# A scan-to-experts entry on Trainium2: two chained norms in two interleaved chunks, the first expert products ahead of the router

**Trace summary.** The page is one execution under the profiler, slowest core; times in us unless marked ns, Lnnn a source line. Parts: engine busy times, 40 slices in busy tenths (PEclk is TensorE's granted clock), DMA queues, the critical chain, the costliest instruction groups (busy, mean ns, idle before and its releaser), DMA issues.

```text
span 759.3 us, 16628 instructions; the slowest of 8 cores (756.6 to 759.3 us)
## 1 busy us (share of the span) xinstructions
PE 722.4 (95%) x5919; PEld 529.5 (70%) x5919; DVE 585.6 (77%) x1048; ACT 615.9 (81%) x1186; POOL 442.8 (58%) x275
## 2 busy tenths in 40 slices
PE   8778999997987999999999999999999999999997
PEld 2335777885744677777777777777777777777875
DVE  4995323588888888888888888888888888888653
ACT  5886647786466789999898998999988899989975
POOL 3882021378788776557656676657566676666320
PEclk9999999999999999999999999999999999999999
DMA  6923000003620100012000210013000200000000
GB/s 182 315 79 87 25 0 2 1 1 112 198 80 9 46 12 2 2 57 92 2 2 19 77 57 1 2 57 93 1 1 2 86 2 1 2 1 2 1 3 18
DMA packets 13766, 32.85 MB, mean 43 GB/s; under 512 B 3068, under 2 KB 5724, under 8 KB 12148
## 3 DMA queue, kind: packets, MB, share of 16 engines
q1 hardware_dynamic: 13684, 31.79, 13.0%
HBM read 27.26 MB, written 4.52 MB: 42 GB/s over the span
## 4 chain that ended last, share of the span: by engine, by line
PE 79%; POOL 5%; DVE 3%; issue 2%; ACT 2%; POOLq 0%; DVEq 0%; ACTq 0%
PE banks L1920 15%; PE banks L1655 13%; PE banks L1807 8%; PE banks L1898 8%; PE banks L1750 7%; PE banks L1989 6%; PE banks L523 4%; PE banks L545 4%; POOL tap_acc L868 4%; PE banks L1883 3%; PE banks L2020 3%; PE banks L1950 1%; PE banks L1731 1%; PE banks L1958 1%; DVE conv_prod L833 1%
## 5 line engine op out<-in xcount | busy, mean ns | idle before, releaser
L1708 POOL TENSOR_TENSOR qk_rot<-qk_rot,rot_b 128x1024 f32<-128x1024 f32 x60 | 142.1, 2369 | 0.1
L1863 POOL TENSOR_TENSOR prob<-prob,row_inv 128x1024 f32<-128x1024 f32 x29 | 55.2, 1903 | 148.3 <-DVE row_inv L1858 148.3
L1715 POOL TENSOR_TENSOR qk_rot<-qk_rot,rnorm 128x1024 f32<-128x1024 f32 x60 | 114.3, 1905 | 27.7 <-ACT rnorm L1679 27.7
L1920 PEld LDWEIGHTS banks<-y_t,w_vo 128*128 128x128 f32 x960 | 117.9, 191 | 15.8 <-issue 13.4
L1920 PE MATMUL banks<-y_t,w_vo 128*128 128x128 f32 x960 | 127.6, 277 | 0.4 <-DVE y_t L1626 0.3
L1655 PE MATMUL banks<-w_qk,x_a 128*128 128x512 f32 x240 | 121.5, 607 | 2.4 <-DVE rot_b L1702 2.4
L1701 DVE TENSOR_TENSOR qk_rot<-banks,rot 128x512 f32<-128x512 f32 x120 | 82.9, 691 | 22.6 <-ACT qk_sq L1661 22.2
L1661 ACT ACTIVATE qk_sq<-banks 128x512 f32<-128x512 f32 x120 | 71.7, 597 | 22.7 <-PE banks L1655 18.6
L1702 DVE TENSOR_TENSOR rot_b<-banks,rot 128x512 f32<-128x512 f32 x120 | 81.6, 680 | 0.0
L1994 ACT ACT_TABLE_LOAD x60 | 77.0, 1283 | 1.0
L1750 PE MATMUL banks<-ident,qk_rot 128*128 128x128 f32 x480 | 73.9, 278 | 3.5 <-issue 2.1
(11 more groups left out here) (211 smaller groups left out, 1424.2 us busy)
## 6 DMA issues: line engine op xcount, KB each, us to landing
w_qk<-in_w_qk SPq DMA_DIRECT2D x6, 1024.0 KB, 5.0
vo_mem<-vo_out SPq DMA_DIRECT2D x8, 512.0 KB, 4.2
w_vo<-vo_mem SPq DMA_DIRECT2D x4, 1024.0 KB, 4.9
wv_t<-in_wv_t SPq DMA_DIRECT2D x12, 256.0 KB, 3.0
w_o<-in_w_o SPq DMA_DIRECT2D x12, 256.0 KB, 3.4
w_up<-in_w_up SPq DMA_DIRECT2D x1, 2048.0 KB
w_dn<-in_w_dn SPq DMA_DIRECT2D x1, 2048.0 KB
w<-in_w SPq DMA_DIRECT2D x6, 341.0 KB, 3.3
```

Of the source, the lines that this page charges most:

```text
L1708: nc.gpsimd.tensor_tensor(both, both, rot_b[:, side * INNER:(side + 1) * INNER], ALU.add).then_inc(S["rope%d" % side], 1)
L1715: nc.gpsimd.tensor_tensor(heads, heads, rnorm[:, u, side * HEADS:(side + 1) * HEADS].unsqueeze(2).broadcast_to([P, HEADS, DH]), ALU.mult). ...
L1920: ins = nc.tensor.matmul(out_bank(u, 6)[:, 0:BLK], w_vo[:, layer % 2, HP * r + hp, :], y_t[:, i, :], start=(i == 0), stop=(i == HEADS - 1))
```

**Old kernel.**

- time, median of 3 runs (lowest to highest): 760.93 us (760.22 to 760.97)
- the profiled execution: time, span of its slowest core: 761.11 us, 759.3 us (core 7)
- spans of the eight cores, in order: 758.7, 757.3, 759.2, 757.4, 757.2, 756.8, 756.6, 759.3 us
- granted TensorE clock of the eight cores, in order: 0.993, 0.995, 0.992, 0.996, 0.994, 0.997, 0.999, 0.992
- busy over the span: TensorE 722.4 us (95%), VectorE 585.6, ScalarE 615.9, GpSimd 442.8
- last product with C (L390) ends, core 7: 63.74 us
- TensorE with no break between pieces of the chain: from 75.39 us to 153.3 us
- one matmul of centring or variance, 256 columns: 405 to 431 ns, 398 ns
- square on ScalarE, 256 columns: 396 ns
- one load of a ScalarE function table: 1283 ns

**Reference program.**

```python
def _L0_attn_ref(u, A_log, W_x, W_dt, b_dt, D_param):      # selective scan, 16 states
    ...
    _, h = jax.lax.associative_scan(_combine, (A_bar, dB_u), axis=1)
    y = jnp.einsum('bldn,bln->bld', h, C_sel)
    return y + u * D_param

def _L0_ffn_ref(x, w_router, w_up, b_up, w_down, b_down):  # 8 experts, 512 wide, top 2
    logits = jnp.einsum('bsd,ed->bse', x, w_router)
    top_logits, idx = jax.lax.top_k(logits, K)
    router_weights = jax.nn.softmax(top_logits, axis=-1)
    h = jnp.einsum('eud,bsd->bseu', w_up, x) + b_up[None, None]
    h = jax.nn.gelu(h, approximate=False)
    y = jnp.einsum('edu,bseu->bsed', w_down, h) + b_down[None, None]
    ...
```

**Modification.**

`entry_norms` takes the place of both passes. It works on two chunks, of 256 and 384 columns, and runs the two norms interleaved: the second norm of chunk 0 goes between the steps of the first norm of chunk 1. The last product of the scan, its sum and x_b are split in the same two chunks. Parts 1, 2 and 3 of the value-output products stand in given places between the norms' matmuls, part 1 in two halves; their copies out of PSUM go from ScalarE to VectorE. The last variance matmul moves to the head of the experts' program, the first four `up` matmuls follow it, and the router's products come behind them. The four idle matmuls in front of the router are gone.

```diff
@@ -116,7 +116,7 @@
     k.norm_outs = k.norm_links = 0
-def norm_pass(nc, k, chunks, src, dst, res=None, ready=None, vo=None):
+def norm_pass(nc, k, chunks, src, dst, res=None, ready=None):
@@ -140,14 +140,8 @@
             pe.wait_ge(N["n_sq"], base + c + 1)
             nc.tensor.matmul(variance(c)[:, 0:n], k.mean[:, :], k.nsq[:, at:at + n], start=True,
                              stop=True).then_inc(N["n_var"], 1)
-        if vo:
-            pe.wait_ge(k.L["vo_kept"], vo)
-            layer_vo(nc, k, pe, vo, 6)
     def scalar(act):
-        if ready and ready(0) == k.stage_done:
-
-            act.preload_act_table_set("natural_log_exp_and_others")
         for c, (at, n) in enumerate(chunks):
             act.wait_ge(N["n_cen"], base + c + 1)
             nc.scalar.activation(k.nsq[:, at:at + n], centred(c)[:, 0:n], ACT.Square).then_inc(N["n_sq"], 1)
@@ -158,8 +152,6 @@
             nc.scalar.activation(rstd, variance(c)[:, 0:n], ACT.Ln, bias=k.eps[:, 0:1]).then_inc(N["n_log"], 1)
             act.wait_ge(N["n_log"], base + c + 1)
             nc.scalar.activation(rstd, rstd, ACT.Exp, scale=-0.5).then_inc(N["n_rstd"], 1)
-        if vo:
-            layer_vo_keep(nc, k, act, vo, 6)
     def vector(dve):
         for c, (at, n) in enumerate(chunks):
@@ -174,6 +166,97 @@
                 ch.link(nc.vector.tensor_tensor(k.nout[:, at:at + n], centred(c)[:, 0:n], k.nrstd[:, at:at + n], ALU.mult))
                 nc.vector.tensor_tensor(dst(at, n), k.nout[:, at:at + n], res(at, n), ALU.add).then_inc(N["n_out"], 1)
+    return {"tensor": tensor, "scalar": scalar, "vector": vector}
+
+
+ENTRY = [(0, 2 * P), (2 * P, MAIN - 2 * P)]
+
+
+def entry_norms(nc, k, scanned):
+
+
+
+
+    N, bank, x_a, x_b, x_in = k.N, k.bank, k.x_a, k.x_b, k.x_in
+    base, links = k.norm_outs, k.norm_links
+    k.norm_outs, k.norm_links = base + 4, links + 2
+    turn = lambda kind, c: base + 2 * kind + c
+    bare = lambda c: slice(ENTRY[c][0], sum(ENTRY[c]))
+    cols = lambda c: slice(PAD + ENTRY[c][0], PAD + sum(ENTRY[c]))
+    centred = lambda c: bank[4 + c][:, 0:ENTRY[c][1]]
+    spread = lambda c: bank[2][:, 0:ENTRY[c][1]] if c else bank[4][:, 2 * P:2 * P + ENTRY[c][1]]
+
+    def centre(pe, kind, c):
+        pe.wait_ge(*((N["n_out"], turn(0, c) + 1) if kind else (scanned[0], c + 1)))
+        src = x_in if kind else x_b
+        nc.tensor.matmul(centred(c), k.centre[:, :], src[:, cols(c)], start=True, stop=True).then_inc(N["n_cen"], 1)
+
+    def square(act, kind, c):
+        act.wait_ge(N["n_cen"], turn(kind, c) + 1)
+        nc.scalar.activation(k.nsq[:, bare(c)], centred(c), ACT.Square).then_inc(N["n_sq"], 1)
+
+    def variance(pe, kind, c):
+        pe.wait_ge(N["n_sq"], turn(kind, c) + 1)
+        nc.tensor.matmul(spread(c), k.mean[:, :], k.nsq[:, bare(c)], start=True, stop=True).then_inc(N["n_var"], 1)
+
+    def log(act, kind, c):
+        act.wait_ge(N["n_var"], turn(kind, c) + 1)
+        nc.scalar.activation(k.nrstd[:, bare(c)], spread(c), ACT.Ln, bias=k.eps[:, 0:1]).then_inc(N["n_log"], 1)
+
+    def root(act, kind, c):
+        act.wait_ge(N["n_log"], turn(kind, c) + 1)
+        nc.scalar.activation(k.nrstd[:, bare(c)], k.nrstd[:, bare(c)], ACT.Exp, scale=-0.5).then_inc(N["n_rstd"], 1)
+
+    def added(dve, c):
+        dve.wait_ge(N["n_rstd"], turn(0, c) + 1)
+        ch = Chain(dve, N["n_link"], links + c)
+        ch.link(nc.vector.tensor_tensor(k.nout[:, bare(c)], centred(c), k.nrstd[:, bare(c)], ALU.mult))
+        nc.vector.tensor_tensor(x_in[:, cols(c)], k.nout[:, bare(c)], k.u_full[:, PRE + ENTRY[c][0]:PRE + sum(ENTRY[c])],
+                                ALU.add).then_inc(N["n_out"], 1)
+
+    def scaled(dve, c):
+        dve.wait_ge(N["n_rstd"], turn(1, c) + 1)
+        nc.vector.tensor_tensor(x_a[:, cols(c)], centred(c), k.nrstd[:, bare(c)], ALU.mult).then_inc(N["n_out"], 1)
+
+    def tensor(pe):
+        pe.wait_ge(k.L["vo_kept"], 1)
+        centre(pe, 0, 0)
+        layer_vo(nc, k, pe, 1, 0, range(2, 4))
+        variance(pe, 0, 0)
+        centre(pe, 0, 1)
+        pe.wait_ge(scanned[0], 2)
+        layer_vo(nc, k, pe, 2, 6)
+        centre(pe, 1, 0)
+        variance(pe, 0, 1)
+        variance(pe, 1, 0)
+        pe.wait_ge(k.L["vo_kept"], 3)
+        layer_vo(nc, k, pe, 3, 6)
+        centre(pe, 1, 1)
+
+    def scalar(act):
+        square(act, 0, 0)
+        log(act, 0, 0)
+        root(act, 0, 0)
+        square(act, 0, 1)
+        square(act, 1, 0)
+        log(act, 0, 1)
+        root(act, 0, 1)
+        log(act, 1, 0)
+        root(act, 1, 0)
+        square(act, 1, 1)
+        log(act, 1, 1)
+        root(act, 1, 1)
+
+    def vector(dve):
+        layer_vo_keep(nc, k, dve, nc.vector.tensor_copy, 1, 0)
+        added(dve, 0)
+        layer_vo_keep(nc, k, dve, nc.vector.tensor_copy, 2, 6)
+        added(dve, 1)
+        scaled(dve, 0)
+        layer_vo_keep(nc, k, dve, nc.vector.tensor_copy, 3, 6)
+        scaled(dve, 1)
+
+    k.last_variance = lambda pe: variance(pe, 1, 1)
     return {"tensor": tensor, "scalar": scalar, "vector": vector}
...
@@ -267,9 +351,13 @@
             if n == 0:
                 pe.wait_ge(k.G["shared_loaded"], 32)
             pe.wait_ge(S["a_hc"], n + 1)
-            for to, at in ((bank[6], slice(0, most)), (bank[7][:, 0:few], slice(most, MAIN))):
-                ins = nc.tensor.matmul(to, k.ident[:, :], hc[:, n % 2, at], start=(n == 0), stop=(n == N_ST - 1))
-            ins.then_inc(S["a_y_mm"], 1)
+            for c, at in enumerate(PARTS):
+                if n == N_ST - 1:
+                    pe.wait_ge(S["a_hc"], n + c + 1)
+                ins = nc.tensor.matmul(bank[6 + c][:, 0:at.stop - at.start], k.ident[:, :], hc[:, n % 2, at], start=(n == 0),
+                                       stop=(n == N_ST - 1))
+                if c or n == N_ST - 1:
+                    ins.then_inc(S["a_y_mm"], 1)
         def b_mm(n):
@@ -302,9 +390,9 @@
                 y_mm(n - 1)
             if n == N_ST - 2:
                 layer_vo(nc, k, pe, 0, 4)
+        pe.wait_ge(S["a_scan"], N_ST)
+        layer_vo(nc, k, pe, 1, 0, range(2))
         y_mm(N_ST - 1)
-        pe.wait_ge(k.L["vo_kept"], 1)
-        layer_vo(nc, k, pe, 1, 4)
     def scalar(act):
         act.wait_ge(*loaded)
...
@@ -339,8 +430,7 @@
                 b_keep(1)
             need(act, S["a_scan"], n)
             nc.scalar.activation(k.banks[:, 0:MAIN], decay[:, PRE:SLEN], ACT.Exp, scale=a_neg[:, n:n + 1]).then_inc(S["a_abar"], 1)
-        layer_vo_keep(nc, k, act, 0, 4)
-        layer_vo_keep(nc, k, act, 1, 4)
+        layer_vo_keep(nc, k, act, act_copy, 0, 4)
     def vector(dve):
         dve.wait_ge(S["a_exp"], 1)
@@ -387,7 +477,8 @@
             dve.wait_ge(S["a_scan"], n + 1)
             need(dve, S["a_y_mm"], n - 1)
             dve.wait_ge(S["a_c_mm"], 2 * n + 2)
-            nc.vector.tensor_tensor(hc[:, n % 2, :], h[:, n % 2, :], c_rep, ALU.mult).then_inc(S["a_hc"], 1)
+            for at in PARTS if n == N_ST - 1 else [slice(0, MAIN)]:
+                nc.vector.tensor_tensor(hc[:, n % 2, at], h[:, n % 2, at], c_rep[:, at], ALU.mult).then_inc(S["a_hc"], 1)
         for n in range(N_ST):
             before(n)
@@ -395,10 +486,11 @@
                 by_c(n - 1)
             scan(n)
         by_c(N_ST - 1)
-        dve.wait_ge(S["a_y_mm"], N_ST)
-        nc.vector.scalar_tensor_tensor(out=x_b[:, PAD:PAD + MAIN], in0=u_all[:, PRE:SLEN],
-                                       scalar=avec[:, N_ST + 1:N_ST + 2], in1=k.banks[:, 6 * BANK:6 * BANK + MAIN], op0=ALU.mult,
-                                       op1=ALU.add).then_inc(S["a_out"], 1)
+        for c, (at, n) in enumerate(ENTRY):
+            dve.wait_ge(S["a_y_mm"], N_ST + c)
+            nc.vector.scalar_tensor_tensor(out=x_b[:, PAD + at:PAD + at + n], in0=u_all[:, PRE + at:PRE + at + n],
+                                           scalar=avec[:, N_ST + 1:N_ST + 2], in1=bank[6 + c][:, 0:n], op0=ALU.mult,
+                                           op1=ALU.add).then_inc(S["a_out"], 1)
     def gpsimd(pool):
         nc.gpsimd.memset(decay[:, 0:1], 0.0)
@@ -416,7 +508,7 @@
         pool.wait_ge(k.L["const_loaded"], 32)
         rotary_table(nc, k, pool, 0)
-    k.stage_done = (S["a_out"], 1)
+    k.stage_done = (S["a_out"], 2)
     return {"tensor": tensor, "scalar": scalar, "vector": vector, "gpsimd": gpsimd}
@@ -497,11 +589,7 @@
     def route(pe):
         pe.wait_ge(k.G["moe_loaded"], 96)
-        pe.wait_ge(k.L["const_loaded"], 32)
-        pe.wait_ge(k.N["n_rstd"], normed + len(WINDOW))
-        keep_busy(nc, pe, k.mask[:, 0, :], bank[3], 4)
-        pe.wait_ge(k.N["n_out"], normed + len(WINDOW))
-        pe.wait_ge(k.L["vo_kept"], 4)
+        pe.wait_ge(k.N["n_out"], normed + len(ENTRY))
         for b in range(TB):
             ins = nc.tensor.matmul(bank[5][:, b * EXPERTS:(b + 1) * EXPERTS], x_a[:, blk(b)], w_r[:, :], start=True,
                                    stop=True)
@@ -518,6 +606,10 @@
         c, e = divmod(i, EXPERTS)
```

(23 more changed lines are left out.)

**Forecast.** No engine full; a chain of dependent norm steps and the router bound the entry. Router 1.2, idle matmuls 1.0, overlap about 2 and low clock about one made 4.8 us, taken as 3.9: 757.0 us, range 754.8 to 760.0.

**After the run.** Run time stayed within half a per cent, down by 0.18%.

| | before | changed |
|---|---|---|
| time, median | 760.93 us | 759.58 us |
| ratio, with its 95% interval | | 0.9982 (0.9975 to 0.9989) |
| the profiled execution: time, span of its slowest core | 761.11, 759.3 us (core 7) | 759.36, 757.6 us (core 3) |
| lowest and highest span of a core in it | 756.6, 759.3 | 754.5, 757.6 |
| cores with a granted clock under 1.00 from 76 to 84 us | 0, 2 and 7 | none |

The change makes the kernel 1.4 us faster; 3.9 us were forecast. Now and then an execution of any of these kernels comes out some per cent longer with a lower clock on one or both dies; ratios compare only the others, and the kernel with one swap has just one such other execution, so it is given no ratio.

What follows compares the result with a forecast made beforehand.

Steps and rivals of the forecast that it cites:

- the entry's gain reaches the end: After the entry, TensorE works unbroken to 153 us and later stages follow in a chain, so the gain arrives nearly whole.
- the router's 1.2 us and the idle matmuls' 1.0 us: Ahead of the first `up`: removing router and idle matmuls from the path was to save 1.2 and 1.0 us.
- the norms overlap and give about 2 us: Between the scan's last sum and the experts: the rest of the gain, about 2 us, from norms that overlap.
- the doubt: Before the experts: without idle matmuls TensorE has more gaps, the clock falls on more cores for longer; then 761.5 us.
- its 4.8 us: At the first `down`: start at 78.1 us instead of core 7's 82.9, about one us of it core 7's low clock.
- The forecast's own layout: Entry timeline in the new order: x_b chunk 0 at 64.3 us, x_in chunks at 67.7 and 71.1, first GELU 75.5.

Runs made afterwards that it cites:

- the kernel with one swap: The changed kernel with chunk 1's first-norm variance put ahead of chunk 0's second-norm centring on TensorE; first GELU stayed at 16.2 us on seven cores, no ratio given.

**Why the prediction was too large.**

The main cause of the outcome: of the parts of this change only the new order of router and experts, and the copies moved off ScalarE, gain; the two-chunk interleaved norms lose. From the start of the scan's last instruction (zero) the norms' last Exp ended at 13.9 us before the change and at 14.9 with it. With the new order and copies but the old three-chunk norms it ended at 13.7, and the first down product came at 17.7, against 18.9 with the whole change and 20.0 before, on cores whose clock stayed up. With the new norms but the router and the idle matmuls in front, the kernel was slower than before (ratio 1.0031, interval 1.0019 to 1.0044). With the new order alone it was as fast as with everything (0.9977, interval 0.9967 to 0.9987, against 0.9982, interval 0.9975 to 0.9989). What the copies add to the order, and what the old norms would give back, is read from the traces; in the times the intervals overlap (0.9969, interval 0.9959 to 0.9980, for order and copies with the old norms).

Point by point:

- **That the entry's gain reaches the end: right.** On cores with an undisturbed clock the change brings the first down product 1.1 us forward (20.0 to 18.9). From the same zero, the layers' first memory clear, right behind the convolution, starts at 149.75 us at the earliest before and at 148.64 after, again 1.1 us. The time moved by 1.4.
- **That the router's 1.2 us and the idle matmuls' 1.0 us leave the path: right, but not worth their sum.** With them gone, ScalarE becomes the last to be ready: last Exp, copies of 1.06 us, table load of 1.28. So the order alone moved the first GELU by 1.1 us (17.3 to 16.2). Taking the copies of two parts off ScalarE gave 1.2 more (15.0). This half of the forecast mechanism stands, but it takes the order and the copies together to give 2.3 us at the first down product, on undisturbed cores and without the new norms.
- **That the norms overlap and give about 2 us: wrong; this is the step that failed.** They ended 1.0 us later. The forecast's own layout did not hold the 2 us either: a GELU at 14.2 from zero behind a table load of 1.28 has the last Exp end at 12.9, only 1.0 us sooner than before. Against the layout, x_b of chunk 0 was 0.5 us late (3.5 for 3.0), x_in of chunk 0 1.1 us (7.4 for 6.4), x_in of chunk 1 1.4 us (11.2 for 9.8), the GELU and the first down product 2.0 to 2.1 us (16.2 for 14.2, 18.9 for 16.8).
- **What else made the norms late: queues in program order.** Chunk 1's squares were ready at 67.67 us, and its variance began only at 68.80, behind a centring that waited for chunk 0; its Ln stood on ScalarE behind chunk 0's square. Altering the order on TensorE alone left the GELU at 16.2. Altering it on TensorE, ScalarE and VectorE together brought it to 15.5. Chunks of 256 and 384 columns also leave a last chunk of 384, where the old norms ended with one of 128: Ln 0.58 against 0.35 us, Exp 0.52 against 0.31. These 0.4 us are close to the 0.5 by which the norms, with these orders altered, still ended behind the old ones (14.2 against 13.7); no run tried other chunks. The products in the gaps were a small part: with three quarters of them left out the GELU came 0.2 us sooner.
- **The clock: its price was set too low, and the doubt was aimed at the wrong part.** The forecast took about one of its 4.8 us at the first down product as the low clock of core 7; before the change that core stood 1.4 us behind the undisturbed ones. It took some cores to dip still, and feared that without the idle matmuls the clock falls on more of them. In the profiled execution of the change it fell on none from 60 to 84 us; before it fell on three. It fell instead where the router and idle matmuls stood behind the new norms (2 of 8 cores), where the products in the gaps were thinned (5 of 8) and where those of part 3 were moved behind the last variance (2 of 8). Each time the first down product of such a core came 0.7 to 3.2 us later, and these kernels' times lie above what their undisturbed cores promise: the one with three orders altered has its first GELU 0.7 us ahead of the change and a ratio of 0.9994 (0.9985 to 1.0003). Yet a clock that stays up is not needed to explain the gain. Over 23 executions of the kernel before and 19 with the change the mean granted clock of all cores was 0.995 in both, the median of the eight spans fell on average from 757.5 to 756.2 us, and the longest from 759.1 to 757.7: a typical core gains about as much as the slowest.
- **What stays open.** Before, a core with the low clock reached its first down product 1.4 to 1.7 us behind the others. That none has it after put the slowest core of the profiled execution 2.7 us ahead there (21.7 to 19.0); at the first memory clear it was 2.2 us ahead (152.4 to 150.2), in the span 1.7 (759.3 to 757.6), and the time gave 1.4. In both profiles some cores have a low clock again between 155 and 190 us. With the change the four cores that kept 1.00 there have spans of 754.5 to 755.2 us, the four that did not (0.95, and 0.90 on core 3, the slowest) 756.9 to 757.6. So this later fall sets the slowest core now; what sets off either fall no run here shows.

The Trainium skill says in "TensorE: Matmul & The Clock Gate", section "Step-by-step: what each phase is for", that a lone matmul cannot hide its drain (its last results still on their way out of the array) while those of a stream do. This case's traces agree: 0.64 to 0.70 us alone, 0.43 in a stream, for the same 256 columns of fp32. The Trainium skill puts a switch of function tables, in "ScalarE: Activation LUTs", section "What ACT_TABLE_LOAD costs", at about 1283 ns for the load and about 1380 ns more for a drain. The load is 1283 ns here, but the switch as a whole took 1.3 us: the last Exp ended at 75.66, the load ran from 75.68 and the GELU began at 76.97. The measurement decides.

**What to carry to other kernels.**

Price a chain of small dependent steps by the chain of waits, where a matmul has its full latency, and not by the mean duration of its group, which holds only in a stream. When one chain of chunks is interleaved with another, write down the order on every engine: a step that is moved forward on one engine gains nothing while its successor stands behind the other chunk on the next. And undo each half of a change by itself: here one half gained 2.3 us at the first down product and the other gave back 1.2.

**What the runs showed of the hardware.**

Where work between dependent matmuls was taken away, the granted clock fell on more cores. Products that look like a burden in the gaps (3.5 us of them in the change) went with a clock of 1.00 on all eight cores from 60 to 84 us of the profiled execution; with 2.6 us of them left out, five of eight cores fell there, with a mean of 0.79 to 0.88 from 68 to 76 us. Over all executions compared (19 and 10) the mean granted clock was 0.9954 with the products and 0.9944 without, and the time did not fall though less was computed (ratios to the kernel before 0.9982 and 0.9987, their intervals overlap). Busy time alone does not tell which core falls: 5.05 of 8 us busy went with 0.88 and 5.00 of 8 with 1.00, and with the new norms behind which router and idle matmuls stood, cores busy for 5.0 to 5.8 of these 8 us kept their clock in the next 8 while two busy for 5.5 and 6.1 fell to 0.57 and 0.59. So a kernel's clock is to be read on all cores and not on one.
